# The first two layers' front in an eight-part transformer kernel: order of TensorE work, second norm, and attention values by batch pair

**Trace summary.** The page is one execution under the profiler, slowest core; times in us unless marked ns, Lnnn a source line. Parts: engine busy times, 40 slices in busy tenths (PEclk is TensorE's granted clock), DMA queues, the critical chain, the costliest instruction groups (busy, mean ns, idle before and its releaser), DMA issues.

```text
span 1129.6 us, 18283 instructions
## 1 busy us (share of the span) xinstructions
PE 982.0 (87%) x5905; PEld 788.7 (70%) x5905; DVE 761.2 (67%) x2019; ACT 636.0 (56%) x1800; POOL 528.5 (47%) x582
## 2 busy tenths in 40 slices
PE   4996998188998786679999999999999989997996
PEld 2473655156587675668888888889888768686785
DVE  3757222276666337778889888888987688767444
ACT  1351443102034354769898989899988754653353
POOL 1340677344654363335545455544553245543453
PEclk8799999689999898989999999999999999988998
DMA  9130699840003765001102020102000063005674
GB/s 387 40 127 10 186 220 210 232 105 1 1 1 142 236 222 196 1 16 47 37 26 62 1 62 2 62 1 62 1 25 1 1 196 73 1 1 196 219 285 155
DMA packets 57551, 108.61 MB, mean 96 GB/s; under 512 B 13872, under 2 KB 35504, under 8 KB 55536
## 3 DMA queue, kind: packets, MB, share of 16 engines
q1 hardware_dynamic: 48208, 89.44, 24.3%
q0 software_dynamic: 9248, 18.00, 6.3%
HBM read 78.67 MB, written 27.42 MB: 94 GB/s over the span
## 4 chain that ended last, share of the span: by engine, by line
PE 44%; DVE 21%; ACT 15%; DMA 7%; issue 7%; POOL 5%; SPq 1%; DVEq 0%; ACTq 0%; POOLq 0%
PE bank L200 21%; PE bank L209 7%; DMA sum<-f_ys,f_index 4%; ACT a_p L2998 4%; ACT a_p L3006 3%; PE bank L1269 2%; PE bank L2548 2%; PE bank L1801 2%; ACT a_qt L2981 2%; POOL f_xs L2119 2%; DVE a_qn L2757 2%; PE bank L498 2%; ACT a_p L2948 1%; DVE f_pick L1003 1%; PE bank L2598 1%
## 5 line engine op out<-in xcount | busy, mean ns | idle before, releaser
L3125 POOL TENSOR_TENSOR a_p<-a_p,a_tot 128x128 f32<-128x128 f32 x64 | 50.6, 809 | 181.9 <-DVE a_tot L2729 181.9
L200 PE MATMUL bank<-a_w_high,a_in 128*128 128x256 f32 x384 | 99.2, 296 | 13.8 <-ACT a_p L3006 5.0
L200 PE MATMUL bank<-a_w_low,a_in 128*128 128x256 f32 x384 | 94.7, 284 | 0.0
L209 PE MATMUL bank<-const 128*128 128x128 f32 x433 | 59.9, 297 | 34.5 <-DVE x L1045 20.3
L200 PEld LDWEIGHTS bank<-a_w_high,a_in 128*128 128x128 f32 x384 | 74.0, 193 | 16.2 <-ACT a_kx L2975 5.5
L209 PEld LDWEIGHTS bank<-const 128*128 128x128 f32 x433 | 55.0, 155 | 38.5 <-DVE x L1045 20.7
L2998 ACT ACTIVATE a_p<-bank,a_top 128x256 f32<-128x256 f32 x128 | 59.2, 480 | 30.8 <-DVE a_top L2781 28.3
L200 PEld LDWEIGHTS bank<-a_w_low,a_in 128*128 128x128 f32 x384 | 74.2, 193 | 0.0
L2781 DVE TENSOR_REDUCE a_top<-bank 128x2 f32<-128x512 f32 (+1 forms) x96 | 57.1, 601 | 20.2 <-PE bank L2548 15.6
L200 PE MATMUL bank<-cols,a_kv 128*128 128x256 f32 x256 | 61.9, 384 | 3.6 <-ACT a_kv L2921 3.6
L259 POOL TENSOR_TENSOR rstd<-var,const 128x4 f32<-128x4 f32 x18 | 19.4, 1079 | 95.6 <-DVE minus_mean L253 95.6
(11 more groups left out here) (433 smaller groups left out, 3091.9 us busy)
## 6 DMA issues: line engine op xcount, KB each, us to landing
experts<-in_experts SPq DMA_DIRECT2D x49, 384.0 KB, 4.4
f_expert<-in_experts SPq DMA_DIRECT2D x31, 384.0 KB, 5.6
third_shelf<-in_groups SPq DMA_DIRECT2D x8, 1024.0 KB, 6.0
f_got<-f_xs SPq DMA_DIRECT2D x10, 516.0 KB, 7.8
third_shelf<-in_groups SPq DMA_DIRECT2D x8, 512.0 KB, 4.4
f_got<-f_ys SPq DMA_DIRECT2D x8, 512.0 KB, 6.0
f_xs<-blank_zero SPq DMA_DIRECT2D x1, 3999.0 KB, 23.0
l_expert<-in_experts SPq DMA_DIRECT2D x10, 384.0 KB, 6.6
```

What stands on the lines that cost most here:

```text
L200: ins = pe.matmul(out, lhs, rhs, start=start and n == 0, stop=stop and n == len(pairs) - 1, skip_group_check=shared)
L209: ins = k.pe.transpose(o, i, ident[0:i.shape[0], 0:i.shape[0]])
L3125: g_.tensor_tensor(cross_probs(m, ti), cross_probs(m, ti), over(m.tot[n % 2][:, first:first + HPG], SC), ALU.mult).then_inc(*s["cross_weig ...
```

**Timings so far.**

| | before |
|---|---|
| median of 3 runs | 1129.97 us |
| the profiled execution: its time, its span | 1130.92 us, 1129.6 us |
| TensorE busy | 982.0 us (87%) |
| VectorE / ScalarE / GpSimd busy | 761.2 / 636.0 / 528.5 us |
| granted TensorE clock, first three of 40 slices | 0.8, 0.7, 0.9 |
| DMA share, slices 5 to 8 (113 to 226 us) | 0.6, 0.9, 0.9, 0.8 |

**Reference program.**

```python
def _layernorm(x, axis=-1, eps=1e-05):
    m = jnp.mean(x, axis=axis, keepdims=True)
    v = jnp.var(x, axis=axis, keepdims=True)
    return (x - m) / jnp.sqrt(v + eps)

x = x + _L0_xattn_ref(_layernorm(x), ctx, ...)   # this change
x = x + _L0_ffn_ref(_layernorm(x), ...)          # 32 experts, 6 per token
x = x + _L1_xattn_ref(_layernorm(x), ctx, ...)   # its keys and values depend on ctx alone
...
```

**Change tried.**

- Sixteen transposes of a constant run ahead of TensorE's first products, and eight more ahead of the summaries. The four bias products and `kvc` are moved ahead of the wait for the scan.
- The second norm's rows, `gamma`, `beta` and the residual add: `beta` is added to x by GpSimd in two wide operations early; VectorE does `(y - mean) * gamma` and then `* rstd + x` for 3 tiles of each half, GpSimd the remaining tile of each half.
- Values: a second, crossed copy of `kvc` (batches of a pair swapped) serves odd heads; one product covers two batches (128 output rows in place of 64), two products a head where there were four. A bank holds the whole head, and two copies of 64 rows empty it. Late heads take two steps where they took three. The key products write the two halves of a pair's keys to match.
- The first feed-forward's norm rows no longer use ScalarE. The fetches of the last six experts (those of the second layer) stand behind the loads of the three sums.

```diff
 def layer1_compress_scalar(k, s):
     k.on_a.wait_ge(*s["kvc_made"].at(1))
+    sides = lambda ap: ap.rearrange("p (c d s) -> p c d s", c=B // 2, d=2)
+    for d in range(2):
+        k.a.activation(sides(k.kvc_crossed[:])[:, :, d, :], sides(k.bank[5][0:KVC, 0:CTX])[:, :, 1 - d, :], ACT.Copy)
     k.a.activation(k.kvc[:], k.bank[5][0:KVC, 0:CTX], ACT.Copy).then_inc(*k.kvc_copied.one())
...
 def layer1_keys_scalar(k, s):
     for n in range(H1 // 2):
         k.on_a.wait_ge(*s["keys_made"].at(n + 1))
-        k.a.activation(k.kq[:, :, 2 * n:2 * n + 2, :], ... ACT.Copy, scale=SOFT1).then_inc(*k.kq_scaled.one())
+        for d in range(2):
+            ins = k.a.activation(k.kq[:, d::2, 2 * n:2 * n + 2, :], bank[:, d, :, :, :], ACT.Copy, scale=SOFT1)
+        ins.then_inc(*k.kq_scaled.one())
+OUT_BANKS = (5, 4)
...
         if r >= 1:
             i = r - 1
-            for pair in range(B // 2):
-                n = 2 * i + pair
-                on.wait_ge(*(pair_free[n] if n < 4 else k.vo_copied.at(n - 3)))
-                for b in range(2):
-                    at = (pair * 2 + b) * SC
-                    ins = pe.matmul(k.bank[1 + n % 4][lo:lo + SC, b * D:(b + 1) * D], k.vhead[i % 3][:, at:at + SC],
-                                    wo[:, i, :], start=True, stop=True)
-                ins.then_inc(*s["wo_made"].one())
+            on.wait_ge(*s["vhead_copied"].at(i + 1))
+            on.wait_ge(*(pair_free[i] if i < len(OUT_BANKS) else k.vo_copied.at(2 * (i - len(OUT_BANKS) + 1))))
+            value_out_tensor(k, s, i, wo[:, i, :], k.bank[OUT_BANKS[i % len(OUT_BANKS)]])
+
+def value_out_tensor(k, s, i, wo, bank):
+    for c in range(B // 2):
+        ins = k.pe.matmul(bank[:, c * D:(c + 1) * D], k.vhead[i % 3][:, c * P:(c + 1) * P], wo, start=True, stop=True)
+    ins.then_inc(*s["wo_made"].one())
+
+def value_out_scalar(k, h, bank):
+    for side in range(2):
+        part, d = slice(side * SC, (side + 1) * SC), (side + h) % 2
+        k.a.activation(k.vo[part, d::2, h // 2, :], bank[part, :].rearrange("p (c d) -> p c d", c=B // 2),
+                       ACT.Copy).then_inc(*k.vo_copied.one())
...
-LATE = 3 * (H1 - EARLY)
+LATE = 2 * (H1 - EARLY)
...
 def layer0_attention_tensor(k, m, s):
     on.wait_ge(*k.const_in)
+    pass_time(k, k.bank[7], 16)
     on.wait_ge(*k.l0_in)
     on.wait_ge(*k.ctx_in)
...
     ins.then_inc(*s["seq_made"].one())
+    for b in range(B):
+        products(pe, k.bank[1 + b][:, 0:D], [(k.c["ones"][0:1, :], w["b_out"][0:1, :])], stop=False)
+    layer1_compress_tensor(k, s)
+    pass_time(k, k.bank[7], 8)
     on.wait_ge(*s["keep_ready"].at(2))
     for b in range(B):
-        products(pe, k.bank[1 + b][:, 0:D], [(m.mean_wide[:, j * B + b, :], w_out[:, j, :]) for j in range(DC)]
-                 + [(k.c["ones"][0:1, :], w["b_out"][0:1, :])]).then_inc(*s["summary_made"].one())
-    layer1_compress_tensor(k, s)
-    layer1_values_tensor(k, s, [s["y_added"].at(TPB * (b + 1)) for b in range(B)])
+        products(pe, k.bank[1 + b][:, 0:D], [(m.mean_wide[:, j * B + b, :], w_out[:, j, :]) for j in range(DC)],
+                 start=False).then_inc(*s["summary_made"].one())
+    layer1_values_tensor(k, s, [k.kvc_copied.at(1), s["y_added"].at(NT)])

 def layer0_attention_vector(k, m, s, s2):
...
+    for half in range(NT // HALF):
+        for i in range(half * HALF, (half + 1) * HALF):
+            if i % TPB == 0:
+                on.wait_ge(*s["summary_made"].at(i // TPB + 1))
             on.wait_ge(*rows[i][0])
-            v.tensor_tensor(m.y[:, i, :], k.rows[:, i, :], k.bank[1 + b][:, 0:D],
+            v.tensor_tensor(m.y[:, i, :], k.rows[:, i, :], k.bank[1 + i // TPB][:, 0:D],
                             ALU.add).then_inc(*s["y_added"].one())
-    normalise_vector(k, s2, m.y, m.y, y_ready, scalar_engine=False)
...
-            v.tensor_tensor(m.y[:, i, :], m.y[:, i, :], w["gamma"], ALU.mult).then_inc(*step.one())
-            on.wait_ge(*step.now())
-            v.tensor_tensor(m.y[:, i, :], m.y[:, i, :], w["beta"], ALU.add).then_inc(*step.one())
-            on.wait_ge(*step.now())
-        v.tensor_tensor(k.x[:, i, :], k.x[:, i, :], m.y[:, i, :], ALU.add).then_inc(*s["x_added"].one())
+        norm_stats_vector(k, s2, half, m.y, y_ready)
+    for half in range(NT // HALF):
+        n = k.moments[half]
...
+        on.wait_ge(*k.beta_added.at(half + 1))
+        for c in VECTOR_TILES:
+            i = half * HALF + c
+            v.scalar_tensor_tensor(m.y[:, i, :], m.y[:, i, :], n.minus[:, c:c + 1], w["gamma"], ALU.add,
+                                   ALU.mult).then_inc(*step.one())
             on.wait_ge(*step.now())
+            v.scalar_tensor_tensor(k.x[:, i, :], m.y[:, i, :], n.rstd[:, c:c + 1], k.x[:, i, :], ALU.mult,
+                                   ALU.add).then_inc(*s["x_added"].one())

 def layer0_attention_pool(k, m, s, s2):
     normalise_pool(k, s, k.x, k.rows, k.x_ready)
+    on.wait_ge(*k.l0_in)
+    rows = rows_of(s)
+    for half in range(NT // HALF):
+        part = slice(half * HALF, (half + 1) * HALF)
+        for r in rows[part]:
+            on.wait_ge(*r[0])
+        g.tensor_tensor(k.x[:, part, :], k.x[:, part, :], under(w["beta"], HALF), ALU.add).then_inc(
+            *k.beta_added.one())
     y_ready = [[s["y_added"].at(i + 1)] for i in range(NT)]
     normalise_pool(k, s2, m.y, m.y, y_ready)
+    for half in range(NT // HALF):
+        i = half * HALF + 2
...
         g.tensor_tensor(m.y[:, i, :], m.y[:, i, :], w["gamma"], ALU.mult).then_inc(*step.one())
         on.wait_ge(*step.now())
-        g.tensor_tensor(m.y[:, i, :], m.y[:, i, :], w["beta"], ALU.add).then_inc(*k.beta_added.one())
+        g.tensor_tensor(k.x[:, i, :], k.x[:, i, :], m.y[:, i, :], ALU.add).then_inc(*s["x_added_g"].one())

 def layer0_ffn_sync(k, m, s):
-        if e < k.experts_end:
+        if e < SPARSE1.first:
...
+    on.wait_ge(*s["experts_closed"].at(E0))
+    for e in range(SPARSE1.first, k.experts_end):
+        fetch_expert(k, e)

 def layer0_ffn_vector(k, m, s):
-    normalise_vector(k, s, k.x, k.rows, k.x_ready)
+    normalise_vector(k, s, k.x, k.rows, k.x_ready, scalar_engine=False)
 def layer0_ffn_scalar(k, m, s):
-    normalise_scalar(k, s, k.x, k.rows, k.x_ready)
```

More of the change, by code:

```diff
@@ L455, in layer1_keys_tensor @@
         on.wait_ge(*k.kq_scaled.at(n - len(KEY_BANKS) + 1))
+        kvc = k.kvc[:].rearrange("p (c d s) -> p d c s", c=B // 2, d=2)
+        parts = bank[0:QC, :].rearrange("p (q c s) -> p q c s", q=4, c=B // 2)
         for i in range(2):
             h = 2 * n + i
-            ins = pe.matmul(bank[0:QC, i * CTX:(i + 1) * CTX], fold[:, h * QC:(h + 1) * QC], k.kvc[:], start=True,
-                            stop=True)
+            ins = pe.matmul(parts[:, 1:3, :, :] if i else parts[:, 0:4:3, :, :], fold[:, h * QC:(h + 1) * QC], kvc,
+                            start=True, stop=True, skip_group_check=True)
         ins.then_inc(*s["keys_made"].one())
@@ L486, in layer1_values_tensor @@
             on.wait_ge(*s["vhead_copied"].at(r - 1))
-            pe.matmul(k.bank[6 + r % 2][:, 0:CTX], uv[:, r, :], k.kvc[:], start=True,
+            pe.matmul(k.bank[6 + r % 2][:, 0:CTX], uv[:, r, :], kept_context(k, r), start=True,
                       stop=True).then_inc(*s["vhead_made"].one())
@@ L518, in layer1_values_scalar @@
         if r >= 1:
[L519 to L522, removed]
-LATE = 3 * (H1 - EARLY)
+            on.wait_ge(*s["wo_made"].at(r))
+            value_out_scalar(k, r - 1, k.bank[OUT_BANKS[(r - 1) % len(OUT_BANKS)]])
+LATE = 2 * (H1 - EARLY)
 def late_value_tensor(k, s, step, bank):
     pe, on = k.pe, k.on_pe
-    i, part = divmod(step, 3)
-    lo = ((EARLY + i) % 2) * SC
+    i, part = divmod(step, 2)
     if part == 0:
@@ L538, in late_value_tensor @@
         uv = k.l1["uv_late"][0:KVC, :].rearrange("p (h d) -> p h d", d=HD1)
-        pe.matmul(bank[:, 0:CTX], uv[:, i, :], k.kvc[:], start=True, stop=True).then_inc(*s["vhead_made"].one())
+        pe.matmul(bank[:, 0:CTX], uv[:, i, :], kept_context(k, EARLY + i), start=True,
+                  stop=True).then_inc(*s["vhead_made"].one())
     else:
@@ L542, in late_value_tensor @@
         on.wait_ge(*s["vhead_copied"].at(i + 1))
[L543 to L548, removed]
+        value_out_tensor(k, s, i, wo[:, i, :], bank)
 def late_value_scalar(k, s, step, bank):
-    i, part = divmod(step, 3)
+    i, part = divmod(step, 2)
     if part == 0:
         k.on_a.wait_ge(*s["vhead_made"].at(i + 1))
-        k.on_a.wait_ge(*s["wo_made"].at(2 * (i - 2)))
+        k.on_a.wait_ge(*s["wo_made"].at(i - 2))
         k.a.activation(k.vhead[i % 3][:], bank[:, 0:CTX], ACT.Copy).then_inc(*s["vhead_copied"].one())
     else:
-        k.on_a.wait_ge(*s["wo_made"].at(2 * i + part))
-        value_out_scalar(k, EARLY + i, part - 1, bank)
+        k.on_a.wait_ge(*s["wo_made"].at(i + 1))
+        value_out_scalar(k, EARLY + i, bank)
 VALUES = dict(pe="vhead_made wo_made", a="vhead_copied")
@@ L564 @@
```

(51 more changed lines are left out.)

12 lines of the change are left out of this document (4 added, 8 removed).

**Forecast.** The prediction took the front to 59.87 us as bounded by TensorE's order, mostly at the half clock. It summed 19 + 4 - 1 = 22 us at the full clock, 14 at the half: likeliest 1108 us, range 1099 to 1117.

**Outcome.** New time over old: 0.9881, so faster.

The changed kernel takes 1115.06 us, the median of 4 runs (1112.27 to 1123.45), against 1132.12 (1125.25 to 1135.17) for the kernel before, the median of the 4 runs it was compared with. These medians are 17 us apart. The measured ratio is 0.9881, 95% interval 0.984 to 0.9923, which is 13.4 us of 1130, and the spans of the two profiled executions differ by 13.8 us; I go by these. The time lies within my range of 1099 to 1117 us, near its upper end: 0.9881 of the 1129.97 us that the range was worked out from is 1116.5. The gain is six tenths of the 22 us forecast.

What follows compares the result with a forecast made beforehand.

Steps and rivals of the forecast that it cites:

- the 22 us forecast: Whole kernel: total gain at the full clock, 19 + 4 - 1 = 22 us; 14 at the half clock.
- the first 60 us are bounded by TensorE's order: Front up to the first feed-forward's transposes at 59.87 us: one serial front, at the half clock for most of it.
- from there the routing chain is unchanged and just starts earlier: Behind the first feed-forward's transposes: the routing keeps its length, so the 19 us won ahead of it carry through.
- 19 us at the turned rows: First feed-forward's transposes start near 40 to 41 us in place of 59.87; 10 to 12 us gained at half clock throughout.
- 1 us for GpSimd's wide adds beside the scan: Front, beside the scan: the wide GpSimd adds cost 1 us, set against the gains.
- The new x at 33 us: Second norm: two passes a tile for three and interleaved stats bring x, ready at 48.9 us, near 33.
- the last y near 24 us: End of the summaries: with bias and compressed context taken out and the full clock, the last y is there near 24 us.
- Values, 6 records for 10: Value heads: 10 records a head become 6; ScalarE's three copies bound a head at about 1.6 us, ending near 38 us.
- Moved fetches, 4 us: Experts' stretch: moving 2.4 MB of fetches behind the sums takes them off the DMA queue, counted as 4 us.
- The two chances in three for the full clock: Front: transposes keep TensorE busy where it idled for 4.83 us; the full clock was given two chances in three.

Runs made afterwards that it cites:

- its second trace: The changed kernel run again with nothing altered, on the same chip as three variants beside it, against the kernel before: ratio 0.9896 (0.9855 to 0.9937).

**Why the direction was right and the size too large.**

*The main cost was the half clock.* The forecast said that the first 60 us are bounded by TensorE's order, mostly at the half clock, and that work in the idle time before the summaries would cure it. That is the main cause of the measured gain of 13.4 us (ratio 0.9881, 0.984 to 0.9923). In the kernel before, the granted clock is 0.50 from 19 to 43 us. The kernel before with nothing changed but TensorE's order (constant transposes, bias products and compressed context ahead of the wait) had 1.00 from 18 to 42 us. It started the turned rows, the sixteen transposes of the first feed-forward's rows, at 46.4 us instead of 59.9, and took 0.990 (0.985 to 0.995) of the time, where the whole change, timed beside it, took 0.9896. Constant transposes alone, with every product where it was, started them at 49.6 us and gave 0.9947 (0.9915 to 0.9978): the clock by itself is about 10 of the 15.4 us that the whole change won there. The rest of the change, the fused norm, the paired values and the moved fetches, added nothing that the times show; without it the logits even came 1.3 us earlier (53.7 against 54.9).

*The step that failed: "from there the routing chain is unchanged and just starts earlier".* The sum was 19 us at the turned rows, plus 4 for moved fetches, less 1 for GpSimd's adds, 22 in all, and it carried the 19 whole to the end. The starts of the turned rows are 15.4 us apart, the copies of the logits, one step further, 10.6. Values and norm both finish earlier, but the values at 41.8 us and the rows only at 44.5, so TensorE now waits 4.05 us where it waited 1.65, and comes back at 1.2 GHz: turned rows 3.65 us instead of 1.94, and the gate, the product that makes the logits, 6.87 instead of 3.74. With 34 constant transposes in that gap they took 1.94 and 3.73 us, and the logits came 4.15 us earlier. A saved wait on one path had become an idle stretch on another engine, and I had not asked what clock it would come back at. Two more microseconds went in the shared expert, which ran at a mean clock of 0.80 instead of 1.00 and left 8.2 us of lead; what lowered the clock there is not shown. Then the stretch of the 32 experts took 2.5 us less, the second layer began 10.8 us earlier, and 3 us more came behind 900 us, in code that is the same, where the sum had no term. That the time fell into the range owes something to these 3 us: it does not support the sum.

*A term mis-sized: 1 us for GpSimd's wide adds beside the scan.* They cost 3. The scans took 3.29 us instead of 1.57, and the scale ahead of them 1.14 instead of 0.26. The late scan let TensorE idle 3.97 us, the clock fell, and the summaries took 5.41 us instead of 3.72. With the same adds behind the scan, x was ready 3.0 us earlier (34.9 for 37.9) and the second layer began 4.2 us earlier. One scan shows the mechanism; this is the tile view of the changed kernel, with shortest, median and longest in ns, and GpSimd's adds by line:

```profile
L636 DVE TENSOR_TENSOR_SCAN l_states<-l_keeps,l_seq x8: 257/258/2015, 16.8 to 19.8; 128x64 f32<-128x64 f32 x8
```

```profile
L695 POOL TENSOR_TENSOR x<-x,l_weights x2: 1985/1986/1988, 14.7 to 16.6; 128x1024 f32<-128x1024 f32 x2
```

The median scan took 0.26 us and one took 2.0, as long as one add; what that one scan took over the others, 1.76 us, is the difference between 3.29 and 1.57. It was not slowed, it waited the add out. The Trainium skill says so on its page "SBUF — State Buffer", section "SBUF: two separate sides": the port pair that VectorE and GpSimd share goes to one of them for a whole instruction, and the other blocks; for VectorE this holds, among others, for operations with two inputs in SBUF, beside a GpSimd operation that reads SBUF. By that section the trace agrees, 2015 ns beside 1986.

*The new x at 33 us.* It came at 37.9. Three of the five are the adds above. The forecast had the last y near 24 us; with the adds behind the scan it was there at 25.6, since VectorE takes the first half's statistics before the second half's y. What else is in the 1.9 us left is not separated. Of VectorE's fused passes the last four took 0.83 to 0.86 us beside GpSimd and 0.48 without it, but this is not where the rest is won: VectorE alone did all eight tiles in the same time (x at 34.98 against 34.83 with GpSimd's help).

*Values, 6 records for 10.* The pace was right (1.69 us a head, three copies on ScalarE, against 1.6 forecast), the reason for a gain was not: the end of the values set nothing. In the kernel before with only TensorE's order they ended at 42.5 us in the old form, and the rows were not there until 46.4.

*Moved fetches, 4 us.* From the shared expert's last copy to the second layer's first statistics, the stretch of the 32 experts, it was 104.3 to 107.3 us in the eleven traces with the fetches moved (mean 105.7) and 106.4 to 109.9 in the six without (mean 107.9; 109.0 in the changed kernel with only the fetches put back). This is about 2 us for the move together with the late values' form, half of what I counted; the eight fewer late steps were not put back alone.

The two chances in three for the full clock asked only whether it would rise early. It did in the trace of the result, and it was lost again in the summaries, at the turned rows and in the shared expert.

**What to carry to other kernels.**

When a stage runs at the half clock, first ask what TensorE idled on just before, and put work or anything else there: 16 and 40 useless transposes in the kernel before were worth 0.5%. They were worth nothing where something else was late: in the changed kernel, whose scan ended 2.3 us later, taking the transposes out moved neither x nor the turned rows by more than 0.1 us against its second trace. After every speedup of another engine, look for the new idle stretch that it opens in TensorE. In this kernel wide GpSimd operations belonged behind VectorE's short ones on the path, not beside them: a 2 us add made a 0.26 us scan take 2 us.

**What the runs showed of the hardware that was not expected.**

- Two fp32 products with 64 output rows run side by side, as the times read, when they write different halves of the rows: 8 records in 1.08 us, against 1.94 when all write one half, and 1.09 when two of one half come before two of the other. Two products of 128 rows, 4 records, took 1.13. In the kernel before with only TensorE's order changed, whose heads write one half in turn, the last two heads together took 2.86 us for 16 records. The Trainium skill states the principle on its page "TensorE: Matmul & The Clock Gate", section "Part 3: Packing small matmuls — row/col tiling": small products at different tile positions of the array run concurrently, and the column position is where the output starts. The trace agrees.
- The clock can stay low under load: in the kernel before TensorE was 97% busy from 19 to 43 us (23.2 of 24 us by the profile, in which weight loads are 11.9 us and four pairs of records one-row bias products) at 0.50 throughout, while the same kernel with the bias products and the compressed context moved ahead, and no transposes, was back at full from about 25 us. What in the stretch kept it low is not settled.
- The length of the wait does not by itself set how long the clock stays low. With the second norm put back as it was, TensorE idled 10.08 us ahead of the turned rows and the gate behind them took 4.23 us; in the changed kernel it idled 4.05 us and the gate took 6.87.
- The stretch of the 32 experts took from 104.3 to 109.9 us over the 17 traces, and the rest behind it, nearly the same code, 896.4 to 904.1 us. Gains of 4 us in the front are plain in the single steps and invisible in the total.
